# Moving four maximum tiles of head 1 into the value stage and spreading the projections in an adaLN attention block

### What is the reference?

```python
q = (x @ w_q).reshape(b, n, 8, 64).transpose(0, 2, 1, 3)
k = (x @ w_k).reshape(b, n, 8, 64).transpose(0, 2, 1, 3)
gates = sigmoid((x @ w_gate).reshape(b, n, 8, 8).transpose(0, 2, 1, 3))
gm = one_hot(argmax(gates, -1), 8) * gates          # one expert per token and head
values = einsum('bhne,ehdk,bnd->bhnk', gm, value_experts, x)
sim = where(causal_mask, -big, einsum('bhid,bhjd->bhij', q * SCALE, k))
out = einsum('bhij,bhjk->bhik', softmax(sim, -1), values)
out = einsum('bhne,ehkd,bhnk->bhnd', gm, output_experts, out).sum(axis=1)
```

### What does the change do?

Head 1's maximum tiles of token tiles 0 to 3 go into the value stage, behind value tiles 47, 49, 53 and 57, in banks 4 and 5. Its tiles 4 to 7 stay in head 0, in two PSUM places in turn (banks 6 and 7, and banks 1 and 2) in place of one, and TensorE's order in head 0 is another. The projections are spread up to value tile 46, head 0's maxima start earlier and stand closer, and one GpSimd subtraction (`lower_keys(1)`) goes from after the value stage into it. Head 1 takes the order of the later heads.

```diff
@@ -31,7 +31,7 @@
 
 
 
-MAX_ORDER = [4, 0, 5, 1, 6, 2, 7, 3]
+MAX_ORDER = [[4, 0, 5, 1, 6, 2, 7, 3], list(range(T))] + [[4, 0, 5, 1, 6, 2, 7, 3]] * (H - 2)
 KEY_ORDER = [[4, 0, 5, 1, 6, 2, 7, 3]] + [[0, 4, 1, 5, 2, 6, 3, 7]] * (H - 1)
 
 
@@ -40,26 +40,24 @@
     ("max", (4,)), ("score", (2,)), ("max", (5,)), ("score", (3,)), ("max", (6, 7)), ("score", (4, 5)),
     ("values", (6, 7)), ("row", ()), ("score", (6, 7)),
 )
-SECOND_ORDER = (
-    ("max", (0, 1)), ("values", (0, 1, 2, 3, 4, 5)), ("max", (2, 3)), ("score", (0, 1)), ("max", (4,)), ("score", (2,)),
-    ("max", (5,)), ("score", (3,)), ("max", (6, 7)), ("score", (4, 5)), ("values", (6, 7)), ("row", ()), ("score", (6, 7)),
-)
+SECOND_ORDER = HEAD_ORDER
 LAST_ORDER = (
     ("values", (0, 1, 2)), ("score", (0, 1)), ("values", (3,)), ("score", (2, 3)), ("values", (4,)), ("score", (4, 5)),
     ("values", (5,)), ("score", (6, 7)), ("values", (6, 7)),
 )
 FIRST_ORDER = (
-    ("score", (0, 1)), ("max", (0, 1)), ("score", (2,)), ("max", (2,)), ("score", (3,)), ("max", (3, 4)), ("score", (4,)),
-    ("max", (5,)), ("score", (5,)), ("max", (6, 7)), ("score", (6, 7)), ("row", ()),
+    ("max", (4,)), ("score", (0, 1)), ("max", (5,)), ("score", (2,)), ("max", (6,)), ("score", (3,)), ("max", (7,)),
+    ("score", (4, 5)), ("row", ()), ("score", (6, 7)),
 )
 
 
 VALUE_ORDER = [(t + i, e) for t in range(0, T, 2) for e in range(E) for i in range(2)]
 PICKS = [sum(e > 0 for _, e in VALUE_ORDER[:n]) for n in range(T * E + 1)]
 
-PROJECTED = {2: 2, 5: 3, 8: 4, 14: 5, 22: 6, 30: 7}
-VALUES_MAX = {10 + 5 * i: i for i in range(T)}
-VALUES_ROW = 49
+PROJECTED = {2: 2, 5: 3, 15: 4, 26: 5, 37: 6, 46: 7}
+VALUES_MAX = {8: 0, 12: 1, 16: 2, 20: 3, 24: 4, 28: 5, 32: 6, 37: 7}
+VALUES_ROW = 43
+VALUES_MAX_2 = {47: 0, 49: 1, 53: 2, 57: 3}
 
 P_AT = [128 * (T * j - j * (j - 1) // 2) for j in range(T + 1)]
 
@@ -284,7 +282,11 @@
 
         def max_slot(h, t):
 
-            return bank(4, 2) if h == 0 else bank(1, 2) if t >= 4 else bank(0)
+            if h == 0:
+                return bank(4, 2)
+            if h == 1:
+                return bank(4 + t % 2) if t < 4 else bank(1 if t % 2 else 6, 2)
+            return bank(1, 2) if t >= 4 else bank(0)
 
         def score_slot(j):
 
@@ -408,7 +410,7 @@
                     pool.wait_ge(k_lo_ready, upto(k_lo_ready, h))
                     pool.wait_ge(score_ps, upto(score_ps, T * (h - 1)))
                 else:
-                    pool.wait_ge(val_ready, upto(val_ready, T if h else 6))
+                    pool.wait_ge(val_ready, upto(val_ready, 6 if h else 2))
                 pool.wait_ge(k_hi_ready, upto(k_hi_ready, h + 1))
                 nc.gpsimd.tensor_tensor(k_l1[own(h), h % 2, :], qk[own(h), 1, h // 2, :],
                                         k_hh[own(h), h % 3, :].bitcast(f32), ALU.subtract).then_inc(k_lo_ready, 1)
@@ -428,15 +430,15 @@
             def batch(last):
                 pool.wait_ge(gate_ready, upto(gate_ready, 1))
                 for t in range(T):
-                    if t == 6:
-                        lower_keys(0)
-                        pool.wait_ge(k_lo_ready, upto(k_lo_ready, 1))
+                    if t in (2, 6):
+                        lower_keys(t // 4)
+                        pool.wait_ge(k_lo_ready, upto(k_lo_ready, 1 + t // 4))
                     done = PICKS[VALUE_ORDER.index((t, E - 1)) + 1]
                     pool.wait_ge(val_picked, upto(val_picked, done))
                     v_t = v_sb[:, t, :, 0:K]
                     g_t = gate[:, t * H:(t + 1) * H].unsqueeze(2).broadcast_to([128, H, K])
                     nc.gpsimd.tensor_tensor(v_t, v_t, g_t, ALU.mult).then_inc(val_ready, 1)
-                lower_keys(1)
+                pool.wait_ge(val_ready, upto(val_ready, T))
                 for h in range(H):
                     pool.wait_ge(k_lo_ready, upto(k_lo_ready, min(h + 2, H)))
                     mask_probabilities(h)
@@ -575,9 +577,9 @@
                         upper_parts(1, n // 2 - 5)
                     if n in (16, 46):
                         upper_queries(n // 46)
-                    if n in (36, 38, 40):
+                    if n in (30, 32, 34):
                         act.wait_ge(proj_ready, upto(proj_ready, 4))
-                        upper_parts(2, n // 2 - 18)
+                        upper_parts(2, n // 2 - 15)
                 act.wait_ge(proj_ready, upto(proj_ready, 2 * HP))
                 act.wait_ge(x1_kept, upto(x1_kept, 1))
                 for h in range(H):
@@ -766,7 +768,7 @@
 
                 def maxima(h, ns):
                     for n in ns:
-                        t = MAX_ORDER[n]
+                        t = MAX_ORDER[h][n]
                         dve.wait_ge(max_ps, upto(max_ps, T * h + n + 1))
                         keys_of = max_slot(h, t)[:, 0:128 * (t + 1)]
                         v.tensor_tensor_reduce(keys_of, keys_of, causal_row[:, N - 128 * (t + 1):N], 1.0, -3e38, ALU.add,
@@ -799,10 +801,12 @@
                         maxima(0, (VALUES_MAX[n],))
                     if n == VALUES_ROW:
                         max_row(0)
+                    if n in VALUES_MAX_2:
+                        maxima(1, (VALUES_MAX_2[n],))
                     if n == 6:
                         lower_queries(0)
-                    if n in (33, 43):
-                        lower_queries(1 + n // 43)
+                    if n in (25, 41):
+                        lower_queries(1 + n // 41)
                 v.memset(v_sb[:, :, :, K:K + 1], 1.0).then_inc(mask_ready, 1)
 
                 def heads_out(h, half):
@@ -816,7 +820,7 @@
                                     rden[:, half, :].unsqueeze(2).broadcast_to([128, 4, K]),
                                     ALU.mult).then_inc(o_ready, 1)
 
-                maxima(1, range(T))
+                maxima(1, range(4, T))
                 max_row(1)
                 for h in range(1, H):
                     if h + 1 < H:
@@ -1047,11 +1051,13 @@
             def batch(last_batch):
                 def max_tile(h, n):
 
-                    t = MAX_ORDER[n]
+                    t = MAX_ORDER[h][n]
                     if (h, n) == (0, 0):
                         pe.wait_ge(proj_ready, upto(proj_ready, 1))
                     elif h == 0:
                         pe.wait_ge(max_ready, upto(max_ready, n))
+                    elif (h, n) == (1, 4):
+                        pe.wait_ge(proj_ready, upto(proj_ready, 2 * HP))
                     elif n >= 2:
                         pe.wait_ge(max_ready, upto(max_ready, T * h + n - 1))
                     elif n == 0:
@@ -1086,6 +1092,8 @@
                             pe.wait_ge(prob_ready, upto(prob_ready, T * h))
                         pe.wait_ge(maxrow_in, upto(maxrow_in, 16 * (h + 1)))
                     dst, off = score_slot(j)
+                    if (h, n) == (0, 0):
+                        pe.wait_ge(max_ready, upto(max_ready, T + 4))
                     if (h, n) == (0, 1):
                         pe.wait_ge(val_first, upto(val_first, T))
                         pe.wait_ge(val_picked, upto(val_picked, T * (E - 1)))
@@ -1143,8 +1151,9 @@
                         max_tiles(0, (VALUES_MAX[n],))
                     if n == VALUES_ROW:
                         max_row(0)
-
-                pe.wait_ge(max_ready, upto(max_ready, T))
+                    if n in VALUES_MAX_2:
+                        max_tiles(1, (VALUES_MAX_2[n],))
+
                 for h in range(H):
                     if h == 1:
                         pe.wait_ge(val_ready, upto(val_ready, T))
```

### Where does the old version spend its time?

How to read it: one execution, slowest core, us unless ns; L and a number is a source line. 1 busy time by engine, 2 the same in 40 slices (tenths; PEclk the granted TensorE clock), 3 DMA queues, 4 the chain that set the end, 5 groups by cost and what they waited for, 6 DMA issues and landing times.

```text
span 980.8 us, 19333 instructions
## 1 busy us (share of the span) xinstructions
PE 936.9 (96%) x8064; PEld 685.0 (70%) x8064; DVE 703.6 (72%) x1466; ACT 400.4 (41%) x514; POOL 243.2 (25%) x350
## 2 busy tenths in 40 slices
PE   6599899999999989999999989999999998999997
PEld 4487688875568778885547868887555876888643
DVE  4679777757778967756787886776667796775762
ACT  3362367532043257743015426764202533775100
POOL 2601544310101244430010144441001033443000
PEclk9699999999999999999999999999999999999999
DMA  9392000120319000030038400003020900002100
GB/s 253 122 10 1 1 3 2 24 66 1 108 22 2 1 2 3 3 88 1 1 108 24 1 1 2 3 3 88 1 85 16 10 1 1 3 2 62 28 1 21
DMA packets 51225, 28.69 MB, mean 29 GB/s; under 512 B 35137, under 2 KB 47810, under 8 KB 50498
## 3 DMA queue, kind: packets, MB, share of 16 engines
q1 hardware_dynamic: 50994, 27.06, 23.6%
q10 hardware_dynamic: 144, 0.39, 0.1%
HBM read 22.99 MB, written 4.33 MB: 28 GB/s over the span
## 4 chain that ended last, share of the span: by engine, by line
PE 86%; DVE 8%; ACT 2%; issue 2%; POOL 1%; DMA 0%; DVEq 0%; ACTq 0%; POOLq 0%
PE PS L1196 22%; PE PS L1118 15%; PE PS L1099 13%; PE PS L1068 8%; PE PS L1043 5%; PE PS L1137 5%; DVE v_sb L797 5%; PE PS L1139 4%; PE PS L1138 4%; PE PS L947 4%; DVE PS L772 2%; POOL v_lo L401 1%; PE PS L961 1%; PE PS L964 1%; ACT p_sb L595 1%
## 5 line engine op out<-in xcount | busy, mean ns | idle before, releaser
L772 DVE CUSTOM_DVE_ANT_0 PS<-PS,causal_row 128x640 f32<-128x640 f32 (+7 forms) x256 | 191.8, 774 | 82.5 <-PE PS L1068 82.1
L595 ACT ACTIVATE p_sb<-PS 128x768 f32<-128x768 f32 (+7 forms) x256 | 156.0, 648 | 175.0 <-PE PS L1099 174.4
L1196 PE MATMUL PS<-qk,o_w 128*128 128x512 f32 x512 | 226.8, 594 | 0.2 <-DVE o_sb L815 0.2
L797 DVE COPY_PREDICATED v_sb<-p_sb,PS 128x512 f32<-128x512 uint32 x224 | 154.6, 743 | 26.6 <-PE PS L1139 23.7
L1196 PEld LDWEIGHTS PS<-qk,o_w 128*128 128x128 f32 x512 | 94.5, 190 | 107.1 <-issue 103.3
L1118 PE MATMUL PS<-v_sb,p_sb 128*64 128x65 f32 x4608 | 159.5, 227 | 0.0
L1118 PEld LDWEIGHTS PS<-v_sb,p_sb 128*64 128x64 f32 x4608 | 146.3, 141 | 16.9 <-issue 10.4
L421 POOL TENSOR_SCALAR_AFFINE_SELECT p_sb<-p_sb 128x128 f32<-128x128 f32 x256 | 91.0, 368 | 209.1 <-ACT p_sb L595 207.0
L858 DVE SCALAR_TENSOR_TENSOR qk<-k_hh,qk 128x1024 f32<-128x1024 f32 x96 | 113.7, 1220 | 12.5 <-PE PS L1196 7.4
L1099 PE MATMUL PS<-q_hl,k_hh 128*128 128x512 f32 (+3 forms) x384 | 117.3, 360 | 5.4 <-DVE v_sb L797 2.1
L1068 PE MATMUL PS<-k_hh,q_hl 128*128 128x512 f32 (+3 forms) x384 | 106.7, 365 | 5.9 <-DVE mrow L779 2.7
(11 more groups left out here) (137 smaller groups left out, 991.2 us busy)
## 6 DMA issues: line engine op xcount, KB each, us to landing
k_hh<-sel_rows SPq DMA_DIRECT2D x24, 256.0 KB, 5.2
v_lo<-v_lower SPq DMA_DIRECT2D x3, 2048.0 KB, 7.9
x_sb<-x SPq DMA_DIRECT2D x4, 512.0 KB, 4.8
qk<-v_exp SPq DMA_DIRECT2D x1, 2048.0 KB, 10.1
o_w<-o_exp SPq DMA_DIRECT2D x4, 512.0 KB, 14.2
v_lower<-v_lo SPq DMA_DIRECT2D x1, 2048.0 KB, 6.2
q_hl<-sel_rows SPq DMA_DIRECT2D x8, 256.0 KB, 3.9
out<-v_sb SPq DMA_DIRECT2D x4, 512.0 KB, 3.2
```

The source lines that it names most:

```text
L595: nc.scalar.activation(p_sb[:, h % 2, P_AT[j]:P_AT[j + 1]], src, ACT.Exp, scale=SCALE).then_inc(prob_ready, 1)
L772: v.tensor_tensor_reduce(keys_of, keys_of, causal_row[:, N - 128 * (t + 1):N], 1.0, -3e38, ALU.add, ALU.max, m8[:, h % 2, t:t + 1]).then_i ...
L797: v.copy_predicated(v_sb[:, t, :, 0:K], pick, tiles(value_slot(n), K)).then_inc(val_picked, 1)
L1196: last = mm(bank(i), o_w[:, n, :], z[:, n % Z_SLOTS, i * 512:(i + 1) * 512], start=n == 0, stop=n == HP * E - 1)
```

### What were the times without the change?

| | before |
|---|---|
| time, median of 3 | 983.94 us |
| the profiled execution's own time, its span | 982.71 us, 980.8 us |
| busy: TensorE, VectorE, ScalarE, GpSimd | 936.9, 703.6, 400.4, 243.2 us |
| second batch: value stage | from 286.8 to 344.0 us |
| second batch: head 0, up to the first maximum tile of head 2 | from 344.0 to 353.96 us |

### What did the forecast say?

The prediction took TensorE's work to bound head 0 after the change and VectorE the value stage's end. It summed -3.0 and -0.2 us over four batches to -13 us, or 971 us, and predicted 971.5 us, range 966 to 979.

### Did it help?

The kernel now needs 1.1% less time.

The kernel after takes 972.33 us (median of six runs, 970.24 to 973.46) against 983.69 us on the same chips: a ratio of 0.9886 (95% interval 0.9872 to 0.9899), 11.4 us less. The profiled execution has a span of 970.13 us against 980.76 us, 10.6 us less.

A forecast was written before the change was run, and what follows sets the result against it.

The forecast's parts named there:

- Head 0: Head 0: one PSUM place makes large maximum matmuls wait for reductions; the change wins 3.0 us in each batch.
- The change takes four small tiles out: Head 0: removing them and alternating the large tiles lets four large reductions, about 4.1 us, run under the scores.
- The bound near 7 us: Head 0: TensorE's 7.55 us less about 0.6 us, in step with the exponentials, in place of 9.9 us.
- The value stage: Value stage: its end stays within 0.7 us of before, entering the sum as -0.2 us.
- its likeliest case: Value stage: the end comes 0.3 us earlier.
- VectorE's backlog: Value stage: its last 14.1 us belong to VectorE, busy 13.71 us; TensorE no longer runs ahead and leaves a backlog.
- This passes on: Behind head 0: TensorE is full from the next head on, so the 3.0 us won in each batch is kept.
- the likeliest case: Whole kernel: 971.5 us predicted.
- The strongest way to a slower kernel: Value stage and head 0: reductions add 2.1 us a batch, head 0 stays 9.9 us: about 992 us; slower, chance 0.05.

### Why the prediction of 971.5 us was right, and what in it was wrong

The time came out at 972.33 us, inside the range of 966 to 979 us. The main cause is the one forecast. In head 0 of the kernel before, head 1's four large maximum tiles shared one PSUM place, so that TensorE and VectorE waited for each other in turn; with a second place, and the first tile started earlier for it, head 0 shrank from 9.96 to 7.18 us. The forecast was 3.0 us a batch, the traces show 2.8. That the time fell within 1 us of the forecast is luck: two other terms were missed, the value stage (+3.7 us) and the clock (about -3 us), and they nearly cancel.

**Head 0, right in mechanism.** The claim was that one PSUM place makes each large maximum matmul wait for the reduction before it. With one place put back into the kernel after, head 0 took 9.4 us and the whole gain was gone (984.45 us, 1.0003 of before, 0.9991 to 1.0015). With the second place alone added to the kernel before, head 0 fell from 9.96 to 8.95 us and the time to 978.97 us (0.9959 of before, 0.9943 to 0.9975). The second place also lets the first large tile be computed ahead of the scores, while the last picks still read the value tiles' banks. With the rest of the change as well, but all eight maximum tiles of head 1 still in head 0, head 0 took 7.69 us: VectorE's wait ahead of its first reduction fell from 1.52 us (second place alone) to 0.51 us. What ends the stage was told a step short: behind the last large reduction of 1.23 us a small one of 0.73 us and the row's transpose and copy still followed. The GpSimd subtraction that left head 0 also lies between those two kernels and was not run by itself; in the trace with the second place alone, no wait of TensorE, VectorE or ScalarE in head 0 ends with GpSimd.

**"The change takes four small tiles out", wrong in its weight.** The bound near 7 us was reasoned from TensorE's work, 7.55 us less about 0.6 us for those tiles, in step with the exponentials. The size came out, for another sum: in the kernel after TensorE is busy for 6.12 of 7.19 us, part of its work now lying ahead of the last pick, and it waits 0.32 and 0.59 us for exponentials and 0.19 us for the last pick. With the four tiles put back into head 0, and the two places kept, the kernel took 971.24 us (0.9877 of before, 0.9861 to 0.9894), no slower than the kernel after: head 0 was 0.51 us longer and the value stage 0.66 us shorter. Moving them is worth nothing that the times show.

**The value stage, wrong.** The forecast was 0.3 us earlier in its likeliest case, 0.2 us in the sum; it became 0.95 us longer (57.38 to 58.33 us). The step that failed is the reading that VectorE's backlog ends the stage while TensorE has room: its work was put at 55.6 us with the added tiles, against the 57.2 us that the stage lasts. The traces show TensorE as the bound. From the first to the last value matmul of the kernel before it was busy for 56.02 of 56.55 us, and the last pick followed 0.10 us behind, so the room was 0.53 us and not 1.6. After, it was busy for 56.64 us and stood still for 0.81 us in one piece. The 0.95 us are therefore 0.66 us for the four small tiles, which the kernel with these tiles back in head 0 gives back (busy 55.98 us, stage 57.67 us), and about 0.3 us by which the new wait exceeds the old ones. The new wait comes from putting head 0's first maximum tile behind value tile 8: VectorE's part of q for it was ready only then. The sum of busy times saw no wait for operands. Spreading the projections left TensorE's busy time as it was (56.02 and 55.98 us); the two waits for picks, 0.43 and 0.10 us, are gone in the rearranged stage. Moving the first maximum tile two value tiles later only moved the wait (1.0 us at the next tile, stage 58.6 us, 974.13 us), so a kernel without either wait was not seen.

**The clock, not foreseen.** "This passes on" held, and more came: head 1 shrank from 13.7 to 12.1 us in three of four batches. In the kernel before, TensorE's granted clock fell to 0.50 for about 3.4 us just behind head 0, from 354.5 us in the second batch. The rows that the prediction worked from end at 354.00 us and show 1.00. Restoring head 1's old order in the kernel after left head 1 at 12.2 us and the time at 972.72 us, so the order is not the cause. With nothing but matmuls whose result nobody reads put into TensorE's waits in head 0 of the kernel before, the trace shows a clock of 1.00 and 12.1 us in every head 1. Its times scattered from 977.4 to 989.5 us, the two longest with the lowest mean clocks (0.983 and 0.982), so that the gain in time by this alone (ratio 0.9985, 0.9959 to 1.0011) is not shown.

**The sum.** Predicted: -3.0 and -0.2 us in each of four batches, -13 us. Measured in the traces: -11.1 us in head 0, +3.7 us in the value stage, -4.9 us in head 1, +1.6 us behind it, which is a fall of the clock in another place; together -10.6 us before rounding. Without what the clock did, head 0 and the value stage alone make -7.4 us, near 976 us: still in the range, but only about 60% of the 12.4 us that the likeliest case promised.

The strongest way to a slower kernel, with reductions adding 2.1 us to VectorE's tail and head 0 unchanged, did not come: the value stage grew by less than half of that and by TensorE's time, and head 0 shrank.

### What carries over to other kernels?

Where a producer and a consumer pass a buffer back and forth, count the places before moving work away: here one more place for the large tiles, free early enough to start ahead of the stage, gave the whole gain in the changed kernel without the four small tiles being moved (971.24 us against 972.33). Before adding work to a stage, find the engine that ends it: compare each engine's last instruction, and not only its busy time, with the stage's end. When work is moved to an earlier slot, check when its operands are there; a balance of busy times does not show that wait. And read the granted clock behind every stage in which TensorE waits: the waits may cost a second time in the stage that follows.

### What did the runs show of the hardware that was not expected?

TensorE's clock fell without a long pause. In head 0 of the kernel before TensorE was busy for about 7.5 of 9.96 us, its longest single waits being 0.9 and 0.7 us, and in the second batch the fall to 0.50 came at 354.5 us, when it was already full again. Each fall lasted about 3.4 us and cost 1.5 to 1.6 us. It does not follow from the work alone: batch 0 of the same kernel, with the same waits, kept 1.00. In the kernel after one fall came in an output stage, from 218.1 to 221.6 us, where the rows show TensorE busy throughout. Each row gives a stretch in us, its length, TensorE's busy time and, as the third figure from the end, the granted clock:

```profile
217.50:218.00 0.50, 0.50 (x2) 0.10 (x1) 0.00 (x0) 0.00 (x0) 0.00 (x0) 1.00 0.00 0
...
218.50:219.00 0.50, 0.50 (x3) 0.49 (x3) 0.00 (x0) 0.00 (x0) 0.00 (x0) 0.50 0.00 0
...
222.00:222.50 0.50, 0.50 (x2) 0.21 (x2) 0.00 (x0) 0.50 (x1) 0.00 (x0) 1.00 0.00 0
```

The column takes two values, 0.50 and 1.00, apart from slices in which it changes. From 214.2 to 218.5 us TensorE was at work on transposes of 128 columns, matmuls of one row and others of 128 columns. Four other traced kernels have a fall in an output stage too: those with the small tiles back, with the first maximum tile later, with one place, and with the second place alone.

The Trainium skill's page "TensorE: Matmul & The Clock Gate", section "Part 1: The HAM clock gate", names two states of the clock, 1.2 and 2.4 GHz, and says that how busy TensorE has been lately decides between them. The traces agree on the two states, and in the trace of the kernel whose waits in head 0 were filled the fall stayed away, which fits. No run here explains the batch that kept 1.00 with the same waits, or the fall in the output stage.
